# Attention on one core: pair sums in two halves and three slots, with the accumulating transfer issued half a pair later

### What is the reference?

```python
q = (x @ Wq.T).reshape(B, L, H, dh)
k = (x @ Wk.T).reshape(B, L, H, dh)
v = (x @ Wv.T).reshape(B, L, H, dh)
attn = jnp.einsum('blhd,bmhd->bhlm', q, k) / scale
p = jax.nn.softmax(attn, axis=-1)
o = jnp.einsum('bhlm,bmhd->blhd', p, v).reshape(B, L, D)
return o @ Wo.T
...
x = x + _attention(_tc_rmsnorm(x, t, g1w, g1b, b1w, b1b), Wq, Wk, Wv, Wo)
return x + _swiglu(_tc_rmsnorm(x, t, g2w, g2b, b2w, b2b), gate_w, hid_w, out_w)
...
x = x + _L0_cond_ref(x, cond_256, ...)
```

### What was edited?

`pair_sum` has three slots in place of two. Each pair sum is made by two instructions of two heads each. A transfer is issued in the program order of GpSimd between the two halves of the following pair; the transfer of a chunk's last pair is issued between the halves of the next chunk's first pair, or at the end. Before it issues, it waits for the transfer two pairs earlier, which writes the same `total` slot. ScalarE's wait counts two increments per pair.

```diff
--- before.py
+++ after.py
@@ -330,6 +330,8 @@
     PER = MAXES // PERIODS
     EXPS = MT * HG
     MSLOTS = 4
+    SUMS = 3
+    MOVED = PERIODS - 2
     ORDER = ("max", "exp", "max", "exp", "exp", "max", "exp", "max", "max", "max", "exp", "exp",
              "max", "exp", "max", "exp")
     QUARTER = MT // HG
@@ -343,7 +345,7 @@
         qbuf = rig.sb("qbuf", [AUG, 4, HG, CH], F32R)
         vbuf = rig.sb("vbuf", [P, 2, MT, P])
         prob = rig.sb("prob", [P, TILES, HG, CH])
-        pair_sum = rig.sb("pair_sum", [P, 2, HG, CH])
+        pair_sum = rig.sb("pair_sum", [P, SUMS, HG, CH])
         total = rig.sb("total", [P, 2, 2, HG, CH])
         o_sb = rig.sb("o_sb", [P, 2, CH])
         den_sb = rig.sb("den_sb", [P, CH])
@@ -477,27 +479,39 @@
 
             @block.gpsimd
             def _(pool):
-                def add_pair(c, j):
-                    pool.wait_ge(exp_done, c * EXPS + 2 * HG * (j + 1))
+                def landed(c, j):
+
+                    pool.wait_ge(total_in[j % 2], c * 48 + 16 * (j // 2))
+
+                def add_half(c, j, half):
                     at = 2 * j % TILES
+                    heads = slice(half * HG // 2, (half + 1) * HG // 2)
+                    if half == 0:
+                        pool.wait_ge(exp_done, c * EXPS + 2 * HG * (j + 1))
                     if j < 2:
 
-                        if c > 1:
+                        if half == 0 and c > 1:
                             pool.wait_ge(smax_free, den_item(c - 1) + MSLOTS + 1)
-                        out = total[:, c % 2, j, :, :]
+                        out = total[:, c % 2, j, heads, :]
                     else:
 
-                        if not (c == 0 and j < 4):
-                            pool.wait_ge(total_in[j % 2], c * 48 + 16 * (j // 2 - 1))
-                        out = pair_sum[:, j % 2, :, :]
-                    pool.tensor_tensor(out, prob[:, at, :, :], prob[:, at + 1, :, :], ALU.add
+                        if half == 0 and j >= 2 + SUMS:
+                            landed(c, j - SUMS)
+                        elif half == 0 and c > 0:
+                            landed(c - 1, j - SUMS + MOVED)
+                        out = pair_sum[:, (c * MOVED + j - 2) % SUMS, heads, :]
+                    pool.tensor_tensor(out, prob[:, at, heads, :], prob[:, at + 1, heads, :], ALU.add
                                        ).then_inc(pair_added, 1)
-                    if j >= 2:
-
-                        pool.wait_ge(pair_added, c * PERIODS + j + 1)
-                        pool.sem_inc(pair_settled, 1)
-                        pool.dma_start(total[:, c % 2, j % 2, :, :], pair_sum[:, j % 2, :, :],
-                                       accum_op=ALU.add).then_inc(total_in[j % 2], 16)
+
+                def move_sum(c, j):
+
+                    pool.wait_ge(pair_added, 2 * (c * PERIODS + j + 1))
+                    if j >= 4:
+                        landed(c, j - 2)
+                    pool.sem_inc(pair_settled, 1)
+                    pool.dma_start(total[:, c % 2, j % 2, :, :],
+                                   pair_sum[:, (c * MOVED + j - 2) % SUMS, :, :],
+                                   accum_op=ALU.add).then_inc(total_in[j % 2], 16)
 
                 def normalize(c):
                     pool.wait_ge(evacuated, c + 1)
@@ -507,13 +521,19 @@
 
                 def chunk(c):
                     for j in range(PERIODS):
-                        add_pair(c, j)
+                        add_half(c, j, 0)
+                        if j > 2:
+                            move_sum(c, j - 1)
+                        elif j == 0 and c > 0:
+                            move_sum(c - 1, PERIODS - 1)
+                        add_half(c, j, 1)
                         if j == PERIODS - 1 and c > 0:
                             normalize(c - 1)
 
                 pool.memset(kbuf[ROWS:AUG, :, :, :].bitcast(F32), 1.0).then_inc(k_ones, 1)
                 for c in range(STAGES):
                     chunk(c)
+                move_sum(STAGES - 1, PERIODS - 1)
                 normalize(STAGES - 1)
 
             @block.scalar
@@ -532,7 +552,7 @@
 
                             act.wait_ge(pv_done, c * MT + i - TILES + 1)
                             if i % 2 == 0:
-                                act.wait_ge(pair_added, c * PERIODS + (i - TILES) // 2 + 1)
+                                act.wait_ge(pair_added, 2 * (c * PERIODS + (i - TILES) // 2 + 1))
                         act.activation(prob[:, i % TILES, h, :], sT[:, s_bank(n), :], ACT.Exp,
                                        scale=SCALE).then_inc(exp_done, 1)
                         if n == 2 * HG - 1 and c > 0:
```

### What does the profiler show before the change?

One profiled execution on the slowest core, in us unless ns is written; L12 is line 12 of the kernel. 1 busy time (PEld: TensorE's weight loads), 2 busy tenths in 40 slices (PEclk: granted clock), 3 DMA queues, 4 the chain that ended last, 5 costly groups with the idle time before them and its releaser, 6 DMA issues. The chain is left out here.

```text
span 3245.9 us, 39631 instructions
## 1 busy us (share of the span) xinstructions
PE 3075.3 (95%) x14960; PEld 2041.0 (63%) x14960; DVE 2047.8 (63%) x2820; ACT 1400.7 (43%) x2501; POOL 1623.8 (50%) x540
## 2 busy tenths in 40 slices
PE   5999699999999999999999995799999988999999
PEld 4777355555555555555555542588888866888887
DVE  4554588888889889888888851843333356333332
ACT  2222076667667666666666663411111133111111
POOL 2000188888888888888888884321112112121110
PEclk9999599999999999999999997899999999999999
DMA  4544468888888888887888666010001030001001
GB/s 155 183 168 162 104 134 177 166 177 174 168 172 170 171 172 169 169 177 165 175 172 171 136 132 195 26 59 20 20 20 51 27 117 23 36 20 39 19 0 52
DMA packets 120953, 376.94 MB, mean 116 GB/s; under 512 B 11328, under 2 KB 28496, under 8 KB 94048
## 3 DMA queue, kind: packets, MB, share of 16 engines
q0 software_dynamic: 30064, 210.86, 31.4%
q1 hardware_dynamic: 90736, 164.02, 17.5%
HBM read 114.53 MB, written 58.72 MB: 53 GB/s over the span
## 5 line engine op out<-in xcount | busy, mean ns | idle before, releaser
L550 DVE TENSOR_REDUCE p_part<-p_smax 128x1 f32<-128x512 f32 x2048 | 1248.0, 681 | 144.6 <-PE p_smax L638 140.8
L536 ACT ACTIVATE p_prob<-p_sT 128x512 f32<-128x512 f32 x2048 | 1059.8, 602 | 534.9 <-PE p_sT L627 509.3
L493 POOL TENSOR_TENSOR p_pair_sum<-p_prob 128x2048 f32<-128x2048 f32 x192 | 899.8, 4687 | 76.6 <-ACT p_prob L536 46.1
L638 PE MATMUL p_smax<-p_kbuf,p_qbuf 96*128 96x512 f32 x2048 | 775.4, 424 | 37.1 <-DMA p_ones<-in_ones 30.4
L627 PE MATMUL p_sT<-p_qbuf,p_kbuf 97*128 97x512 f32 x2048 | 746.5, 405 | 10.4 <-ACT p_prob L536 10.0
L1076 PE MATMUL p_bank<-p_h,p_w_part 128*128 128x512 f32 x3072 | 720.4, 390 | 0.0
L1076 PEld LDWEIGHTS p_bank<-p_h,p_w_part 128*128 128x128 f32 x3072 | 577.1, 188 | 126.0
L638 PEld LDWEIGHTS p_smax<-p_kbuf,p_qbuf 96*128 96x128 f32 x2048 | 394.7, 193 | 326.3 <-DVE p_part L550 174.7
L627 PEld LDWEIGHTS p_sT<-p_qbuf,p_kbuf 97*128 97x128 f32 x2048 | 386.9, 189 | 180.1 <-ACT p_prob L536 121.5
L656 PE MATMUL p_o_ps<-p_prob,p_vbuf 128*32 128x512 f32 x4096 | 496.9, 603 | 0.0
L994 DVE TENSOR_TENSOR p_act_sb<-p_bank,p_act_sb 128x512 f32<-128x512 f32 x128 | 88.5, 692 | 561.0 <-ACT p_act_sb L905 561.0
(11 more groups left out here) (77 smaller groups left out, 1466.0 us busy)
## 6 DMA issues: line engine op xcount, KB each, us to landing
p_total<-p_pair_sum POOLq DMA_DIRECT2D x192, 1024.0 KB, 7.1
qk_scr<-p_out_qk SPq DMA_DIRECT2D x128, 256.0 KB, 2.2
p_kbuf<-qk_scr SPq DMA_DIRECT2D x96, 256.0 KB, 7.7
p_qbuf<-qk_scr SPq DMA_DIRECT2D x96, 256.0 KB, 7.5
p_scratch<-in_w_blocks SPq DMA_DIRECT2D x16, 1536.0 KB, 6.3
p_xc<-in_xT POOLq DMA_DIRECT2D x8, 1024.0 KB, 9.0
v_scr<-p_out_v SPq DMA_DIRECT2D x32, 256.0 KB, 2.2
p_vbuf<-v_scr SPq DMA_DIRECT2D x32, 256.0 KB, 8.7
```

The lines of the kernel that those rows point to most:

```text
L493: pool.tensor_tensor(out, prob[:, at, :, :], prob[:, at + 1, :, :], ALU.add).then_inc(pair_added, 1)
L536: act.activation(prob[:, i % TILES, h, :], sT[:, s_bank(n), :], ACT.Exp, scale=SCALE).then_inc(exp_done, 1)
L550: dve.tensor_reduce(part[:, k // KC, k % KC:k % KC + 1], smax[:, slot, :], AX_X, ALU.max).then_inc(smax_free, 1)
L638: pe.matmul(smax[:, slot, :], qbuf[0:ROWS, c % 4, h, q * P:(q + 1) * P], kbuf[0:ROWS, c // CPB % 2, h, kc * CH:(kc + 1) * CH], start=True, ...
```

### What were the times without the change?

| what | value |
|---|---|
| median of three runs | 3246.49 us |
| profiled execution: time, span | 3247.62 us, 3245.9 us |
| PE, DVE, ACT, POOL busy over the whole span | 95%, 63%, 43%, 50% |
| pair sums into `pair_sum` (L493) | 192, mean 4687 ns |
| pair sums into `total` (L493) | 64, mean 4863 ns |
| issue of the accumulating transfer (L499) | 192, mean 869 ns |
| accumulating transfer, issue to landing | median 7.1 us, 1024 KB |

### What happened to the run time?

About level: a run takes 0.21% less time than it did.

The changed kernel takes 3238.61 us (median of 22 runs, 3233.57 to 3242.27), and the kernel before 3244.81 us (22 runs, 3241.89 to 3248.23). The ratio is 0.9979 with a 95% interval of 0.9972 to 0.9985: faster by 0.21%, or 6.2 us between the medians.

What follows compares the result with a forecast made beforehand. The prediction took TensorE to bound the attention stage. From 3246.5 us it took 3 us for exponentials' waits and 2 us for the stage's end, giving 3241.5 us; it predicted 3241 us, range 3231 to 3249 us.

Steps and rivals of the forecast that it cites:

- TensorE bounds the stage: Attention stage: PE is busy 1425.39 of 1440 us, so at most some 14 us of its own gaps can be won.
- POOL's saving becomes idle time: Attention stage: POOL already waits 48 times for exponentials, so most of what it saves per pair becomes its idle time.
- A pair with its transfer: POOL in attention: time per pair including its transfer falls from about 6.05 to 5.4 us, below TensorE's 5.83 us.
- exponentials that waited for POOL: Attention stage: exponentials waited for POOL three times, 5.7 us in total, of which 3 us were counted as gain.
- the end of the stage: Last chunk, POOL back to back: its last four pairs go from 23.25 to 21.5 us, so 2 us are won.
- the later transfers cost the denominators nothing: Transfers start some 1.8 us later; denominators are read about 12 us after the last pair, a landing takes 7.1 us.
- the row maxima's transfer: Small transfer sharing DMA engines; TensorE waits 30 times, 32.8 us; half a microsecond either way per chunk is 15 us.
- the counted terms: The gains put into the sum: 3 us from exponentials waiting for POOL and 2 us at the end of the stage.
- The other side: Strongest way to a slower kernel: row maxima land 0.4 us later in each of 31 chunks, about 3254 us; slower 0.11.

### Why was the prediction right or wrong?

The main cause of the gain is the place of the accumulating transfers among the other DMA traffic, and only to a small part POOL's time. Before the change an accumulating transfer of 1024 KB was issued some 2 us ahead of the 8 KB transfer that carries the next chunk's row maxima, which then landed after 5.4 us, often too late for the scores that open the next chunk. With the transfers half a pair later the row maxima land after 2.4 us, no score waits for them, and the last period of the chunk is at its usual 6.39 us in all but one of 30 chunks; that is 7.4 of the 9.2 us by which 30 profiled chunks became shorter. Another 1.5 us came from exponentials that no longer wait for POOL. With halves and three slots but the transfers in their old place the kernel took 1.0004 of the time before; with whole sums and only two of a chunk's six transfers moved it took 0.9981, as the full change does with 0.9979. Two profiles part the cause from POOL's speed. In the kernel before with only the row maxima sent earlier, POOL worked as before and no last period exceeded 6.38 us, though the moved transpose cost as much elsewhere. In the changed kernel with each pair split into one head and three, POOL had the same slack, but the row maxima landed after 5.1 us and the last periods lost 3.2 us.

The predicted 3241 us and the range of 3231 to 3249 us hold the measured 3238.61 us, but the gain of 5 us that it counted came for the most part from a term that it had left out:

- That TensorE bounds the stage and at most some 14 us of its gaps can be won was right: the gaps in 1440 us fell from 14.6 to 9.1 us.
- That POOL's saving becomes idle time was right: its waits for exponentials grew from 45.2 to 144.6 us. A pair with its transfer was put at 5.4 us; in the timeline it takes 5.6 us (first half at 971.30 us, second done at 976.90 us).
- Three microseconds were counted for exponentials that waited for POOL. The waits went, but were worth 1.5 us.
- Two microseconds were counted for the end of the stage. None were won: the last issue comes only 0.6 us sooner, as the multiply of the chunk before now stands ahead of it, and its transfer takes 9.1 us to land in place of 7.0 us. The last multiply starts 40.3 us after the first of the last four sums, against 38.9 us before.
- That the later transfers cost the denominators nothing was right: in both kernels TensorE waits only ahead of the last chunk's denominators. But they are read 18.7 us (median) after a chunk's last sum ends, and not about 12 us as stated, and the last transfer now lands 3.7 us ahead of them in place of 10.7 us.
- The step that failed is the row maxima's transfer, which was kept out of the sum as half a microsecond per chunk either way. It was rightly named as what shares the DMA engines with the moved transfers, but it was given no sign: before, an issue stood 2.1 us ahead of the rows, and in the changed kernel, where POOL works in step with the exponentials, the last one stands 5.3 us ahead of them and the next 0.55 us behind. The waits were worth 7.4 us, the largest term. So the middle of the forecast was near by luck: of its 5 us of gain the counted terms gave 1.5 us.
- The other side, rows that land 0.4 us later in each chunk and 3254 us in all, didn't come about: they land 3.0 us earlier.

What stays open: the medians differ by 6.2 us and the chunks of the profiled executions by 9.2 us. The profile of before is of an execution of 3247.62 us, 2.8 us above its median, that of the changed kernel of one of 3234.29 us, 4.3 us below its own; 3.6 us of their distance lie ahead of the attention chunks. A second profile of the changed kernel has chunks of the same length, but the kernel before was profiled once, and the share of its row waits that a usual execution has wasn't measured.

### What carries over to other kernels?

Where a small transfer lies on the critical path, look at what large transfer was issued in the microseconds ahead of it: moving the large one behind it can give more than making its issuing engine faster (here 7.4 against 1.5 us). Judge a wait of TensorE by the matmul's own idle time and by the period's length against the shortest of its kind, as a weight load's wait can include a gap that is always there (here 0.84 us). When an engine off the critical path gets faster, ask at what new times it will issue its transfers, and put that into the sum with its sign.

### What did the runs show of the hardware?

The delay of the small transfer lies ahead of its first packet. In the DMA records of six kernels, in which the last accumulating transfer left at different times ahead of it, its sixteen 512-byte packets begin 1.24 us after the send when that transfer left 8.2 us before, 1.25 us at 5.3 us, 2.2 us at 4.2 us, 4.3 us at 2.1 us and 5.0 us at 1.4 us: in the last three cases some 6.4 us after the large transfer's issue, which itself lands after 7.0 to 7.3 us. By then, in the median, all 128 records of 8192 bytes of the large transfer have begun. So it waits for most of the large transfer, although POOL issues the one and SyncE the other, and the trace has them on different queues. Only at 0.57 us behind it does it get in earlier, at 3.5 us, when a median of 75 of the 128 records have begun.

By the Trainium skill, "DMA: Bandwidth & Descriptors", section "Queues, rings and completion order", each DMA engine takes turns between its queues and drains a whole packet, typically about 9 to 17 descriptors, before it switches. The trace agrees in so far as the small transfer's packets begin behind records of the other queue. An estimate that takes a record for a descriptor gives each of 16 engines 8 of the 128 records; if these were one packet, the wait for all 128 would follow, but not the entry after 75. What makes up a packet here, no run tests.

The moved transfers delayed others that nobody waits for: between 520 and 1960 us the loads of K land after 10.9 us in place of 7.7 us and those of V after 12.2 us in place of 8.7 us, while the loads of Q fell from 7.5 to 5.0 us and the stores of o from 6.6 to 3.4 us. And a pair in two halves costs little more on POOL than in one: 4.74 us for both against 4.60 us where no issue stands between the halves, and 5.01 us against 4.69 us in the mean.
